# Pair products of a recommendation tower: two turns on TensorE and copies, against a round trip through DRAM

## What was changed

The gram matmul now takes all 54 columns of two samples against all 54, so a unit holds whole 27 x 27 squares, and ScalarE copies a unit in one instruction where there were three. When all eight units of a group are copied, SyncE writes four blocks (27 partitions of 6,912 bytes each, about 187 KB a block) to a scratch in DRAM, waits for all of them, and reads the 351 pairs back by 16 strided transfers, one pair per partition in runs of 256 bytes (1,404 runs). `zT` is then split by one ScalarE copy and one VectorE subtraction. Both turns, their copies and `Z` are gone. Picks 2 to 7 and the first transposes of the next group now stand between the gram and layer 1. The loads of the ids for later one-hots stand behind the reads on SyncE, the one of one-hot 9 of the next group first.

```diff
-PROWS = PAIR * SLOTS - 1
+PROWS = PAIR * SLOTS
+SWEEPS = [(d, s, SLOTS - s) for d, s in [(d, 1) for d in range(1, SLOTS // 2 + 1)] + [(SLOTS // 2 + 1,) * 2]]
...
+            def write_squares(g):
+                sync.wait_ge(gram_ready, GUNITS * (g + 1))
+                if g >= 2:
+                    sync.wait_ge(z_loaded, 16 * len(READS) * (g - 1))
+                for j in range(NJ):
+                    t, k = divmod(j, PAIR)
+                    r0 = TILE_COLS * t + SLOTS * k
+                    sync.dma_start(squares[g % 2, j, :, :, :], G[r0:r0 + SLOTS, SLOTS * k:SLOTS * (k + 1), :]
+                                   ).then_inc(squares_written, 16)
+
+            def read_pairs(g):
+                sync.wait_ge(squares_written, 16 * WRITES * (g + 1))
+                if g:
+                    sync.wait_ge(z_hi_ready, g)
+                    sync.wait_ge(z_lo_ready, g)
...
+                cells = squares[g % 2, :, :, :, :].rearrange("j s f p -> (s f) j p")
+                for c, row, cell, n in READS:
+                    sync.dma_start(zT[row:row + n, c, :].rearrange("m (j p) -> m j p", j=NJ),
+                                   cells[cell:cell + (SLOTS + 1) * (n - 1) + 1:SLOTS + 1, :, :]
+                                   ).then_inc(z_loaded, 16)
...
+            load_next_rows(range(NX, 2 * NX - 1))
+            for g in range(NGROUP):
+                if g + 2 < NGROUP:
+                    load_gather_inputs(g + 2)
+                write_squares(g)
+                read_pairs(g)
+                load_next_rows(range(NX * (g + 2) - 1, NX * (g + 3) - 1))
...
                 layer1_dense(g)
-                turn_gram(g)
-                if more:
-                    pick(g + 1, 2)
-                    pick(g + 1, 3)
-                turn_pairs(g)
-                if more:
-                    pick(g + 1, 4)
+                if more:
+                    for k in (2, 3, 4, 5):
+                        pick(g + 1, k)
+                    transpose_rows(g + 1, range(NT))
+                    for k in (6, 7):
+                        pick(g + 1, k)
                 layer1(g)
                 if more:
-                    for k in (5, 6, 7):
-                        pick(g + 1, k)
+                    pick(g + 1, 8)
                 layer2(g)
                 if more:
-                    transpose_rows(g + 1, range(NT))
-                    pick(g + 1, 8)
                     pick(g + 1, 9)
...
-                    nc.scalar.activation(out, src[:, 1, :, :], ACT.Copy).then_inc(block_copied, 1)
-                    act.wait_ge(block_copied, GUNITS * g + u + 1)
-                    for r0 in (0, TILE_COLS):
-                        last = nc.scalar.activation(out[r0:r0 + NF, :, :], src[r0:r0 + NF, 0, :, :], ACT.Copy)
-                    last.then_inc(bank_empty[b], 1)
+                    nc.scalar.activation(G[:, :, UNIT_P * u:UNIT_P * (u + 1)],
+                                         bank[b][0:ROWS, 0:UNIT_P * PROWS].rearrange("m (k c) -> m c k", k=UNIT_P),
+                                         ACT.Copy).then_inc(bank_empty[b], 1)
...
+                act.wait_ge(z_loaded, 16 * len(READS) * (g + 1))
+                nc.scalar.activation(zT_hi[:, :, :], zT[:, :, :], ACT.Copy).then_inc(z_hi_ready, 1)
...
-                onehots([3, 4, 5])
...
+                onehots([3, 4, 5, 6, 7, 8, 9])
+                dve.wait_ge(z_hi_ready, g + 1)
+                nc.vector.tensor_tensor(zT_lo[:, :, :], zT[:, :, :], zT_hi[:, :, :].bitcast(F32), op=ALU.subtract
+                                        ).then_inc(z_lo_ready, 1)
...
-    nc = bacc.Bacc("TRN2", target_bir_lowering=False, num_devices=1, dynamic_dma_scratch_size=4096)
+    nc = bacc.Bacc("TRN2", target_bir_lowering=False, num_devices=1, dynamic_dma_scratch_size=2048)
```

More of the change, by code:

```diff
@@ L59, with sweep_parts @@
 ORDER = GATHERED + PICKED
[L62 to L77, removed]
+SWEEPS = [(d, s, SLOTS - s) for d, s in [(d, 1) for d in range(1, SLOTS // 2 + 1)] + [(SLOTS // 2 + 1,) * 2]]
+PAIRS = [divmod((SLOTS + 1) * (s0 + k) - d, SLOTS) for d, s0, n in SWEEPS for k in range(n)]
+CHUNK = [min(P, len(PAIRS) - c) for c in range(0, len(PAIRS), P)]
+def sweep_parts():
+    first = 0
+    for d, s, n in SWEEPS:
+        while n:
+            c, row = divmod(first, P)
+            take = min(n, P - row)
+            yield c, row, (SLOTS + 1) * s - d, take
+            first, s, n = first + take, s + take, n - take
+READS = list(sweep_parts())
+WRITES = NJ
 H1, H2 = 512, 256
@@ L89 @@
 GUNITS = NP // UNIT_P
-GTUNITS = [list(range(s, min(s + 8, NF), 2)) for s in range(0, NF, 8)]
-NGT = len(GTUNITS)
 PICK_UNITS = [list(range(k, min(k + 2, NX))) for k in range(0, NX, 2)]
@@ L107, in bank_of @@
         return (T0, T1, G0, T0, T1)[u] if u < NT else (H0, H1B, T0, T1, H0)[u - NT]
-    if kind == "GT":
-        return (T0, T1, G0, G1)[u]
-    return {"G": (G0, G1) * (GUNITS // 2), "ZT": (T0, T1), "L1": (H0, H1B), "L2": (H0, G1), "L3": (G1,)}[kind][u]
+    return {"G": (G0, G1) * (GUNITS // 2), "L1": (H0, H1B), "L2": (H0, G1), "L3": (G1,)}[kind][u]
 def group_uses(g):
@@ L120, in group_uses @@
     out += uses("PICK", [0], g + 1) if more else []
[L121 to L124, removed]
+    out += uses("G", range(4, GUNITS)) + uses("L1", [0, 1])
+    if more:
+        out += uses("PICK", [1, 2], g + 1) + uses("T", range(NT), g + 1) + uses("PICK", [3], g + 1)
     out += uses("L2", [0, 1])
-    out += uses("T", range(NT), g + 1) + uses("PICK", [4], g + 1) if more else []
+    out += uses("PICK", [4], g + 1) if more else []
     return out + uses("L3", [0])
@@ L138, in build @@
 def build(nc, dense, idx, rows, gathered_tables, picked_tables, w1p, w1a, w1b, b1, w2, b2, w3,
-          ident_in, vid_in, y):
+          ident_in, vid_in, squares, y):
     with ExitStack() as ctx:
@@ L151, in build @@
         ET = sb("ET", [P, NP, NJ, SLOTS])
-        shared = sb("shared", [P, max(STAGE * VC * D, NF * NP + NJ * ZCOLS + 2 * GROUP)])
+        GCOLS = PROWS * NP
+        shared = sb("shared", [P, max(STAGE * VC * D, GCOLS)])
         raw = shared[:, 0:STAGE * VC * D].rearrange("p (n m) -> p n m", n=STAGE)
-        G = shared[0:ROWS, 0:NF * NP].rearrange("q (f p) -> q f p", p=NP)
-        Z = shared[:, NF * NP:NF * NP + NJ * ZCOLS].rearrange("p (j m) -> p j m", j=NJ)
-        y_row = shared[0:1, NF * NP + NJ * ZCOLS:NF * NP + NJ * ZCOLS + 2 * GROUP].rearrange("a (h s) -> a h s", h=2)
+        G = shared[0:ROWS, 0:GCOLS].rearrange("q (c p) -> q c p", p=NP)
+        y_row = sb("y_row", [1, GROUP])
+        zT = sb("zT", [P, len(CHUNK), GROUP])
         table_hi = sb("table_hi", [P, NX, VC * D], F32R)
@@ L210, in build @@
         w2_ready = sem("w2_ready")
+        gram_ready = sem("gram_ready")
+        squares_written = sem("squares_written")
+        z_cleared = sem("z_cleared")
+        z_loaded = sem("z_loaded")
         z_hi_ready = sem("z_hi_ready")
+        z_lo_ready = sem("z_lo_ready")
         x_hi_ready = sem("x_hi_ready")
@@ L224, in build @@
         bank_empty = [sem(f"bank_empty{b}") for b in range(8)]
-        block_copied = sem("block_copied")
         h2_first = sem("h2_first")
         h2_weighted = sem("h2_weighted")
-        y_stored = [sem(f"y_stored{h}") for h in (0, 1)]
+        y_stored = sem("y_stored")
         block = ctx.enter_context(nc.Block())
@@ L324, in _, with load_next_rows @@
             sync.dma_start(w1b_raw, w1b).then_inc(w1b_loaded, 16)
-            for g in range(1, NGROUP):
+            def write_squares(g):
+                sync.wait_ge(gram_ready, GUNITS * (g + 1))
                 if g >= 2:
[L327 to L331, removed]
+                    sync.wait_ge(z_loaded, 16 * len(READS) * (g - 1))
[9 more added lines that the diff above has]
+                    sync.wait_ge(z_lo_ready, g)
+                else:
+                    sync.wait_ge(z_cleared, 1)
+                cells = squares[g % 2, :, :, :, :].rearrange("j s f p -> (s f) j p")
[3 more added lines that the diff above has]
+                                   ).then_inc(z_loaded, 16)
+            def load_next_rows(ns):
+                for n in ns:
+                    if n < NX * NGROUP:
+                        load_rows(*divmod(n, NX))
+            load_next_rows(range(NX, 2 * NX - 1))
[5 more added lines that the diff above has]
+                load_next_rows(range(NX * (g + 2) - 1, NX * (g + 3) - 1))
+            sync.wait_ge(y_stored, NGROUP * 16)
         @block.gpsimd
@@ L402, in gram @@
                         for t in (0, 1):
-                            pair = ET[:, p, PAIR * t:PAIR * (t + 1), :]
+                            pair = ET[:, p, PAIR * t:PAIR * (t + 1), :].rearrange("d j s -> d (j s)")
                             r0 = TILE_COLS * t
                             last = nc.tensor.matmul(
-                                bank[b][r0:r0 + PROWS, k * PAIR * NF:(k + 1) * PAIR * NF].rearrange(
-                                    "m (j f) -> m j f", j=PAIR),
```

(96 more changed lines are left out.)

## What the kernel has to compute

```python
e = jnp.stack([tbl_0[ids[:, 0]], ..., tbl_25[ids[:, 25]]], axis=1)   # 2048 x 26 x 128
sd = jnp.einsum('bfd,bd->bf', e, dense)
ss = jnp.einsum('bfd,bgd->bfg', e, e)
pairs = ss[:, iu, ju]                      # iu, ju = triu_indices(26, k=1)
h = jnp.concatenate([dense, sd, pairs, dense], axis=1)
h = jnp.maximum(h @ W_top1 + b_top1, 0.0)  # 607 x 512 (both uses of dense are summed into one weight)
h = jnp.maximum(h @ W_top2 + b_top2, 0.0)  # 512 x 256
y = h @ W_top3                             # 256 x 1
```

## The kernel as it stood

| what | value |
|---|---|
| profiled execution, its own time | 402.16 us |
| its span | 400.3 us, granted TensorE clock 0.995 |
| PE busy | 351.4 us, 88% |
| DVE / ACT / POOL busy | 268.6 / 222.1 / 245.4 us |
| stretch 211.10 to 256.50 us (one group in the middle) | 45.40 us: PE busy 43.05, DVE 31.49, ACT 26.24, POOL 34.42; DMA share 0.37 |
| waits of PE between 100 and 347 us | one-hots 5.4 us, `bank_T` turn for its copies 4.0 us, gram for its copies 2.2 us |

### Profiler output for the unedited kernel

One profiled execution on the slowest core, in us unless ns is written; L12 is line 12 of the kernel. 1 busy time (PEld: TensorE's weight loads), 2 busy tenths in 40 slices (PEclk: granted clock), 3 DMA queues, 4 the chain that ended last, 5 costly groups with the idle time before them and its releaser, 6 DMA issues.

```text
span 400.3 us, 10842 instructions
## 1 busy us (share of the span) xinstructions
PE 351.4 (88%) x4362; PEld 329.7 (82%) x4362; DVE 268.6 (67%) x769; ACT 222.1 (55%) x588; POOL 245.4 (61%) x260
## 2 busy tenths in 40 slices
PE   0785669989999999989999899989999899999876
PEld 0775669888899889888899889888898889899765
DVE  2999887668656777577756777587756676573232
ACT  3255366625774356634875357724775367724872
POOL 5777247777777777777777777777777577000000
PEclk9989999999999999999999999999999999999999
DMA  7977754333443344333343334333343243000000
GB/s 192 321 235 234 149 75 106 79 85 80 83 99 80 81 94 96 79 78 82 87 104 81 79 96 92 84 67 85 85 107 80 66 87 81 9 0 2 4 0 2
DMA packets 27507, 36.32 MB, mean 91 GB/s; under 512 B 8505, under 2 KB 21441, under 8 KB 27457
## 3 DMA queue, kind: packets, MB, share of 16 engines
q1 hardware_dynamic: 17984, 17.70, 18.4%
q0 software_dynamic: 8192, 16.79, 17.3%
q10 hardware_dynamic: 1280, 1.13, 0.9%
HBM read 35.59 MB, written 0.01 MB: 89 GB/s over the span
## 4 chain that ended last, share of the span: by engine, by line
PE 51%; ACT 22%; DVE 20%; issue 5%; DMA 1%; SPq 0%; DVEq 0%
PE bank_E L368 20%; DVE onehot L689 12%; ACT shared L596 10%; PE bank_G L405 9%; ACT shared L580 4%; PE bank_T L387 4%; DVE table_lo L773 3%; PE bank_H L421 3%; ACT h1T_hi L619 3%; PE bank_H L456 2%; ACT shared L577 2%; PE bank_H L387 2%; PE bank_H L478 2%; DVE shared L742 2%; PE bank_G L478 2%
## 5 line engine op out<-in xcount | busy, mean ns | idle before, releaser
L350 POOL DMA_INDIRECT E<-in_tbl,idx x256 | 245.2, 958 | 93.9 <-issue 76.6
L689 DVE TENSOR_SCALAR onehot<-rows,vid 128x256 fp32r<-128x256 int32 x640 | 198.3, 383 | 38.5 <-PE bank_E L368 30.4
L368 PE MATMUL bank_E<-onehot,table_hi 128*128 128x256 f32 x640 | 164.6, 295 | 28.5 <-DVE table_lo L773 21.2
L368 PE MATMUL bank_E<-onehot,table_lo 128*128 128x256 f32 x640 | 159.0, 286 | 0.0
L368 PEld LDWEIGHTS bank_E<-onehot,table_hi 128*128 128x128 f32 x640 | 124.6, 195 | 33.1 <-DVE table_lo L773 22.7
L368 PEld LDWEIGHTS bank_E<-onehot,table_lo 128*128 128x128 f32 x640 | 125.0, 195 | 0.0
L564 ACT ACTIVATE ET<-bank_E 128x512 f32<-128x512 f32 x40 | 32.7, 817 | 80.1 <-PE bank_E L368 79.9
L405 PE MATMUL bank_G<-ET 128*53 128x52 f32 x2048 | 60.2, 214 | 9.3 <-ACT shared L580 4.5
L405 PEld LDWEIGHTS bank_G<-ET 128*53 128x53 f32 x2048 | 54.6, 129 | 15.9 <-ACT shared L580 8.9
L580 ACT ACTIVATE shared<-bank_G 26x208 f32<-26x208 f32 x128 | 42.7, 334 | 2.8
L596 ACT ACTIVATE shared<-bank_T 64x104 f32<-64x104 f32 (+7 forms) x120 | 27.6, 230 | 9.2 <-PE bank_T L431 7.8
(11 more groups left out here) (74 smaller groups left out, 369.9 us busy)
## 6 DMA issues: line engine op xcount, KB each, us to landing
rows<-in_rows SPq DMA_DIRECT2D x80, 128.0 KB
shared<-in_tbl SPq DMA_DIRECT2D x10, 512.0 KB, 4.7
E<-in_tbl,idx POOLq DMA_INDIRECT x256
dense<-in_dense SPq DMA_DIRECT2D x8, 128.0 KB
E<-in_w1p ACTq DMA_DIRECT2D x1, 768.0 KB, 8.1
shared<-in_w SPq DMA_DIRECT2D x1, 512.0 KB, 3.9
E<-in_w1a ACTq DMA_DIRECT2D x1, 256.0 KB, 10.4
shared<-in_w1b SPq DMA_DIRECT2D x1, 256.0 KB, 2.6
```

Of the source, the lines that this page charges most:

```text
L350: pool.indirect_dma_start(out=E[:, tile % ETILES, table, :], out_offset=None, in_=gathered_tables[table], in_offset=bass.IndirectOffsetOnA ...
L368: last = nc.tensor.matmul(bank[bank_of(("PICK", g, unit))][:, half * GROUP:(half + 1) * GROUP], part[:, k, c * D:(c + 1) * D], onehot[:, n ...
L689: last = nc.vector.tensor_scalar(onehot[:, n % RING, c, :], rows_sb[n % ROWRING][:, :], vid[:, c:c + 1], None, op0=ALU.is_equal)
```

## A guess before measuring

The prediction took TensorE as the bound in the middle groups, 43.05 us busy of 45.40 us. From 402 us it took 22 saved, added 21 for stalls and 8 for the last group: 409, predicted as 408 us, range 389 to 428.

## Measured

Run time went down by 2.7%.

| | before | after |
|---|---|---|
| ratio after / before | | 0.973 (95% interval 0.968 to 0.978), so about 391 us against 402.1 |
| runs | 401.76 to 403.7 us | 390.69, 392.62, 399.64, 401.06 us (median 396.13) |
| profiled execution, span | 402.16, 400.3 us | 390.69, 388.9 us |
| from the end of the first group's gram to that of the last | 64.33 to 381.94: 317.6 us | 62.32 to 359.88: 297.6 us |
| from there to the end of the span | 18.4 us | 29.0 us |

The two longer runs have mean granted TensorE clocks of 0.949 and 0.957, the two shorter ones 0.969 and 0.965; the ratio is that of the shorter two.

What follows compares the result with a forecast made beforehand.

Steps and rivals of the forecast that it cites:

- a hidden round trip leaves 42.2 us a group, 22 us saved: Middle groups: 45.40 us falls to 42.2 us if the DRAM round trip stays hidden, 22 us saved over seven groups.
- TensorE's work: Middle groups: 21 transposes gone save about 2.3 us per group; the wider gram adds some 0.3 us.
- the waits for the copies of the turn and of the gram: Middle groups: these TensorE waits vanish, about 1.2 us per group.
- The stall: At layer 1: TensorE stands about 3 us per group, which takes 21 us back.
- The round trip: Behind the gram: writes 7 us, read issue 7 us, landing about 3 us; nearly 19 us with the high part.
- The cover: Behind the gram: picks 1 to 7 at 2.11 us, dense part 1.4 us, transposes 2.1 us; some 18.4 us.
- The last group: Nothing to hide behind: low-part matmuls start some 18 us after the gram, less 2 us, against 8.2; 8 us more.
- The 2 us that I took off for faster gram copies: Last group: faster gram copies take 2 us off the some 18 us before the low-part matmuls.
- The sum: Whole kernel: 402 - 22 + 21 + 8 = 409 us, predicted as 408 us.
- The strongest way to the other side: Issue-paced transfers, id load landing beside the last read: stall under 1 us per group, about 391 us; chance faster 0.30.

## Afterwards

### Why the prediction was wrong

The forecast was 408 us with a range of 389 to 428; the kernel takes about 391 us, 2.7% less than before. I expected a loss, and it is a gain. The range's low end held the time, the direction was wrong.

The main cause of the gain is that TensorE, the bound of every middle group, has less to do: in the seven steps from the end of the first group's gram to that of the last it was busy 299.5 us before and 281.5 us after, 18.0 of the 20.0 us gained there. The 21 transposes per group that went had taken 19.1 us; a low clock behind two waits took 3.7 us back in layer 1. Putting 21 transposes per group back as dead work made the kernel 420.7 us. The trip through DRAM that replaces them runs beneath work that was moved to stand behind the gram; with TensorE's old order the kernel took 448.2 us. TensorE's idle time barely changed (18.1 to 16.0 us), since a new wait for the low part (11.4 us) took the place of the old waits. With VectorE making the low part ahead of a one-hot that it does not need, that new wait is gone: 277.4 us busy, 4.0 us idle, and the kernel takes 375.7 us. A middle group took 45.5 us before; in the measured kernel three middle groups at the full clock take 41.6 to 42.8 us, and with the low part first one takes 40.0 us.

**Failed step: a hidden round trip leaves 42.2 us a group, 22 us saved.** In the seven steps, 317.6 us before and 281.4 us with the low part first, 36 us are saved, not 22. The two terms of that sum were both too small.

- *TensorE's work.* I took off 2.3 us of turns per group and added 0.3 us for a wider gram, 2.0 net. Its busy time fell by 3.2 us per group. The turns were 2.7 us of it (19.1 us in seven steps), and the costs that I named, 0.42 us and 0.66 us for four, give 2.7 for 13 and 8 transposes as well: 2.3 was a wrong sum. The gram became cheaper, not dearer: 7.5 us busy in a group before, 7.1 us after, when it no longer stops for its copies. Its width costs next to nothing: 64 records took 1.71 us at 52 columns and 1.74 us at 54, 27 ns each. The Trainium skill, "TensorE: Matmul & The Clock Gate", section "Wait — 56ns, not 53.3ns?", says that start-to-start never drops below about 25 ns however narrow the matmul is; the trace agrees, with 27 ns at both widths.
- *TensorE's idle time.* I took off 1.2 us per group, the waits for the copies of the turn and of the gram. It fell by 2.0 us per group (18.1 to 4.0 us in seven steps). I left out the picks' waits for one-hots, 7.2 us in the seven steps. With picks 2 to 5 in a row they vanish; with the old order put back they return (5.2 us).

**The stall, TensorE standing idle around layer 1, predicted at 3 us per group and 21 us in all, was half right.** The mechanism was as forecast: layer 1 waits for the low part, which stands behind one-hot 9 and its late id load. The wait itself is 1.6 us a group on average (0.8 to 2.6, 11.4 us in seven). The round trip was shorter than my sum. In a middle group it took 15.3 us from the gram's end to the landed pairs (190.34 to 205.67; 14.8 to 16.9 in all seven), where I had about 18: writes 6.7 against 7 us, issue of the reads 6.3 against 7, the last landing some 1.7 against 3, a term that had no row behind it. The cover was 17.3 us against 18.4, since picks in a row run at 1.92 us instead of 2.11. The seven steps lose 16 us against the kernel with the low part first: 12.0 us of idle time, 2.2 of them a wait for gathered rows, and 4.1 us of busy time, mostly a lower clock behind two of the waits. So the 21 us were high by 5.

**The last group, predicted at 8 us more, cost 10.6 us.** It has no other work to hide behind: TensorE waits 14.2 us for the high part. The low-part matmuls start 18.7 us after the gram's end, where I had 18, and 8.2 us before the change. The trip was shorter than my sum here too, 14.9 us, but the twelve matmuls ahead of them run at a low clock behind the wait, 2.93 us instead of 1.4. The 2 us that I took off for faster gram copies do not appear in this stretch; the copies speed up the gram, which lies ahead of it.

**The sum, told again from measurements:** 2.0 us saved ahead of the first gram's end, 36 us by a hidden trip, 16 us taken back by the wait for the low part and what comes with it, and 10.6 us by the last group: 11.4 us less. The strongest way to the other side that I named had the right direction and time (391 us), but for another reason, a stall under 1 us. The stall stayed at 1.6 us; it was the base below it that was lower, so that match is luck.

**Open:** how much the new order of the picks alone would give the kernel before, with its turns kept, was not run; so how much of the vanished waits for one-hots needs the trip through DRAM stays open. How many of the writes' 6.7 us come from using only 27 partitions a block was not tried either. The Trainium skill, "DMA: Bandwidth & Descriptors", section "Why a DMA increments its semaphore by 16 and not by 1", has a transfer use the largest number of engines up to 16 that divides the slowest dimension of both sides; by that I estimate 9 for 27 partitions, and no run here shows it.

### What to carry to other kernels

- A long transfer in place of short on-chip steps pays when the bound engine has other ready work that can stand between its start and its use. Count both to the microsecond: here 15.3 us of trip, 0.84 us of copy behind it and 17.3 us of cover give 391 us, and moving about 8 us of that cover away gives 448 us.
- Once the data comes in time, look at what the consumer's operands queue behind on other engines. Swapping one subtraction with one unrelated one-hot took the kernel from about 391 to 375.7 us.
- When sizing what a change frees, take the bound engine's idle time of a whole group from the window table, not only the waits of the code that goes: here a group went from 45.50 to 40.04 us once the last wait was gone, 2.2 of these 5.5 us were idle time, and of the old idle time nearly half lay outside the turns and the gram.

### What the runs showed that I had not expected

- A wait of TensorE can cost more than its length. With the old order put back, the granted clock was at 0.50 (1.2 GHz) behind each of the seven waits of about 7 us, and the next 18 matmuls took 4.0 to 4.2 us instead of 2.1. Behind the shorter waits for the low part the clock fell in two of seven groups, both with a wait of 2.2 us (0.64 and 0.63 over 4.6 us, 1.4 to 1.5 us lost each), and stayed at 1.00 in the others, the one with 2.6 us too. The Trainium skill, "TensorE: Matmul & The Clock Gate", section "What's actually happening", calls the throttled state the default, which activity releases; the trace agrees in that, from the first gram on, the clock is low only in and behind waits.
- Half a microsecond more of ScalarE per gram unit made 26 us in the kernel after. The gram stands ahead of the round trip there, and the loss shows up in several places at once: 9.7 us of idle time in the waits for the gram's copies and for the low and the high part, and 13.2 us of longer matmuls, over half of them at a low clock in layer 1.
- Strided reads of 256-byte runs kept up with their issue: 16 transfers were issued in 6.3 us, and the last had landed about 1.7 us behind the last issue.
